# Moving the splits of q and k of the second batch of layer 1 from VectorE to GpSimd, behind three pairs of heads

### What is the reference?

```python
def _attn(x, w_qkv, b_qkv, w_proj, b_proj):
    qkv = (x @ w_qkv + b_qkv).reshape(b, n, 3, H, HD)
    q, k, v = ...                                   # each (b, H, n, HD)
    scores = jnp.einsum('bhnd,bhmd->bhnm', q, k) * HD ** (-0.5)
    attn = jax.nn.softmax(scores, axis=-1)
    out = jnp.einsum('bhnm,bhmd->bhnd', attn, v)
    return out.transpose(0, 2, 1, 3).reshape(b, n, d) @ w_proj + b_proj
x = x + gate_a * _attn(_modulate(_ln(x), shift_a, scale_a), ...)
h = gelu(_modulate(_ln(x), shift_f, scale_f) @ w_fc1 + b_fc1) @ w_fc2 + b_fc2
return x + gate_f * h
```

### What was edited?

The three passes over each of the three chunks of q and k of layer 1's second batch are done by GpSimd. It does chunk 0 in slot (0, 2), chunk 1 in slot (1, 0) and chunk 2 in slot (1, 2), each time behind the transfers of the maxima of the pair that it issues in that slot. VectorE does nothing for these chunks any more, and SyncE waits for GpSimd's signal before it stores a chunk. The same helper serves batch 1 of layer 0, where nothing changes.

```diff
+PART_SPLITS = (("slot", B, 0, 2), ("slot", B, 1, 0), ("slot", B, 1, 2))
...
                     for c in range(first, min(last, 3)):
-                        if n == 1:
-                            sp.wait_ge(qk_pool, c + 1)
+                        if n % B:
+                            sp.wait_ge(qk_pool, 3 * (n // B) + c + 1)
                         else:
                             sp.wait_ge(qk_split, 3 * max(n - 1, 0) + c + 1)
...
+            def split_part(n, c, copied):
+
+                rows = (P, P, 2 * NH)[c]
+                f, q = qkf[n][0:rows, c, :], qkp[n]
+                pool.wait_ge(t_free, copied)
+                link(G_.tensor_tensor(f, f, q[0:rows, c, 0, :], ALU.subtract))
+                link(G_.tensor_copy(q[0:rows, c, 1, :], f))
+                G_.tensor_tensor(q[0:rows, c, 2, :], f, q[0:rows, c, 1, :], ALU.subtract).then_inc(qk_pool, 1)
...
-            first_copied = T_AT[WHERE[("qkv", 0, 1, 0, QKV)]]
-            for c, rows in ((0, P), (1, P), (2, 2 * NH)):
-                f, q = qkf[1][0:rows, c, :], qkp[1]
-                pool.wait_ge(t_free, first_copied + c + 1)
-                link(G_.tensor_tensor(f, f, q[0:rows, c, 0, :], ALU.subtract))
-                link(G_.tensor_copy(q[0:rows, c, 1, :], f))
-                G_.tensor_tensor(q[0:rows, c, 2, :], f, q[0:rows, c, 1, :], ALU.subtract).then_inc(qk_pool, 1)
+            for c in range(3):
+                split_part(1, c, T_AT[WHERE[("qkv", 0, 1, 0, QKV)]] + c + 1)
...
                     if rest_of:
                         split_next()
+                if stage in PART_SPLITS:
+                    c = PART_SPLITS.index(stage)
+                    split_part(B + 1, c, T_AT[WHERE[("qkv", 1, 1, c, c + 1)]] + 1)
...
                     if n == B * L - 1:
-                        for c in chunks:
-                            beside.append(split_chunk(n, c, T_AT[i] + c - first + 1))
                         continue
```

### Where does the old version spend its time?

One profiled execution on the slowest core, in us unless ns is written; L12 is line 12 of the kernel. 1 busy time (PEld: TensorE's weight loads), 2 busy tenths in 40 slices (PEclk: granted clock), 3 DMA queues, 4 the chain that ended last, 5 costly groups with the idle time before them and its releaser, 6 DMA issues.

```text
span 405.8 us, 6383 instructions
## 1 busy us (share of the span) xinstructions
PE 353.0 (87%) x2087; PEld 156.6 (39%) x2087; DVE 297.2 (73%) x845; ACT 217.8 (54%) x441; POOL 108.9 (27%) x202
## 2 busy tenths in 40 slices
PE   8799979888878888999999987839898888887996
PEld 5445322222222333685846625503132222322555
DVE  7971888999998755273498166796989998972733
ACT  2344127798878765406154230236778887786330
POOL 5409995886554000000000001111144221110000
PEclk9899998999999998999999999977999999999999
DMA  7034763256313000000001430000342000000001
GB/s 192 9 83 106 184 132 77 74 152 186 90 36 93 3 0 2 0 2 1 2 0 41 117 107 0 2 0 0 83 121 65 2 3 0 3 0 2 1 2 58
DMA packets 20491, 20.62 MB, mean 51 GB/s; under 512 B 6613, under 2 KB 17322, under 8 KB 20458
## 3 DMA queue, kind: packets, MB, share of 16 engines
q1 hardware_dynamic: 14366, 17.23, 15.8%
q0 software_dynamic: 4448, 2.14, 2.8%
q10 hardware_dynamic: 1644, 0.85, 0.7%
HBM read 15.84 MB, written 4.14 MB: 49 GB/s over the span
## 4 chain that ended last, share of the span: by engine, by line
PE 48%; DVE 40%; issue 5%; DMA 3%; ACT 2%; SPq 1%; DVEq 0%; ACTq 0%
DVE nmax L1058 22%; PE bank L1422 11%; PE bank L1406 8%; PE bank L1280 6%; PE bank L1450 4%; PE bank L1432 3%; PE bank L1487 2%; PE bank L1409 2%; DVE hN L750 2%; DVE hN L790 2%; PE bank L1469 2%; ACT prob L1230 1%; DMA Qs<-mT 1%; PE bank L1363 1%; PE bank L1329 1%
## 5 line engine op out<-in xcount | busy, mean ns | idle before, releaser
L1058 DVE TENSOR_REDUCE nmax<-bank 128x1 f32<-128x512 f32 x256 | 162.8, 681 | 29.8 <-PE bank L1450 29.1
L1230 ACT ACTIVATE prob<-bank 128x512 f32<-128x512 f32 x256 | 133.4, 602 | 37.2 <-PE bank L1469 30.0
L1450 PE MATMUL bank<-Ks,Qs 54*128 54x512 bf16 x256 | 83.3, 390 | 22.5 <-DVE nmax L1058 19.9
L1469 PE MATMUL bank<-Qs,Ks 56*128 56x512 bf16 x256 | 83.4, 391 | 10.4 <-ACT prob L1230 6.1
L658 POOL DMA_DIRECT2D Qs<-mT x32 | 17.6, 552 | 204.2 <-ACT mT L1237 204.2
L1280 PE MATMUL bank<-prob,Va 128*32 128x512 f32 x512 | 71.5, 634 | 0.1
L1211 ACT ACTIVATE big<-bank 128x512 f32<-128x512 f32 (+1 forms) x46 | 27.4, 597 | 58.8 <-PE bank L1409 58.8
L1450 PEld LDWEIGHTS bank<-Ks,Qs 54*128 54x128 bf16 x256 | 19.6, 94 | 94.0 <-DVE nmax L1058 75.3
L1422 PE MATMUL bank<-w,big 128*128 128x144 f32 (+1 forms) x320 | 43.8, 303 | 2.2 <-DVE nmax L1058 2.2
L1422 PEld LDWEIGHTS bank<-w,big 128*128 128x128 f32 (+1 forms) x320 | 37.5, 189 | 7.6 <-DVE nmax L1058 2.8
L1406 PE MATMUL bank<-hTb,w 128*128 128x512 f32 x72 | 37.0, 595 | 0.0
(11 more groups left out here) (178 smaller groups left out, 443.9 us busy)
## 6 DMA issues: line engine op xcount, KB each, us to landing
qk_parts<-prob SPq DMA_DIRECT2D x8, 192.0 KB
mod<-modulation SPq DMA_DIRECT2D x5, 288.0 KB, 4.3
Ks<-qk_parts SPq DMA_DIRECT2D x12, 108.0 KB
Qs<-qk_parts SPq DMA_DIRECT2D x24, 54.0 KB
Qs<-qk_parts SPq DMA_DIRECT2D x36, 36.0 KB
w<-in_L_cond_w_dram SPq DMA_DIRECT2D x3, 432.0 KB, 4.2
w<-in_L_cond_w_dram SPq DMA_DIRECT2D x4, 288.0 KB, 3.3
qk_parts<-staged SPq DMA_DIRECT2D x4, 192.0 KB
```

The source lines that it names most:

```text
L1058: V.tensor_reduce(nmax[:, half, q * NT + tile:q * NT + tile + 1], bank[:, :], AX.X, ALU.max, negate=True).then_inc(s_free, 1)
L1230: A.activation(probs[:, k % 2, j ^ 1, :], bank[:, :], ACT.Exp, scale=SCALE).then_inc(t_free, 1)
L1450: M.matmul(bank[:, :], Qs[b][rows, p, tile * P:(tile + 1) * P], Ks[b][rows, p, :], start=True, stop=True).then_inc(s_full, 1)
L1469: M.matmul(bank[:, :], Ks[b][rows, p, k * P:(k + 1) * P], Qs[b][rows, p, :], start=True, stop=True).then_inc(t_full, 1)
```

### What were the times without the change?

| | |
|---|---|
| time, median of 3 runs | 412.06 us (409.19, 412.06, 434.77) |
| the profiled execution | 407.91 us, span 405.8 us |
| busy: PE, DVE, ACT, POOL | 353.0, 297.2, 217.8, 108.9 us |
| chain that ended last | PE 48%, DVE 40%, issue 5%, DMA 3% |
| VectorE row maxima (L1058) | 256 of 681 ns, 162.8 us |

### Did it help?

The edit cost 1.8% of the run time.

The changed kernel took 419.29 us in the median of 4 runs (413.43 to 422.86), against 411.19 us before; every ratio here is taken over undisturbed runs alone, and this one is 1.018, with a 95% interval of 1.012 to 1.025. So the kernel is slower, and whether by more than 2% stays open. Two of the four runs, at 422.33 and 422.86 us, had a mean granted clock of TensorE of 0.93, against 0.96 in the other two. In the profiled one the clock was low ahead of the change already (0.73 from 240 to 272 us).

A forecast was written before the change was run, and what follows sets the result against it. VectorE's row maxima were taken to bound the kernel from 298 us on; 5.6 us of wait, gain included, and 1.0 of clock make 6.6 us over 409 to 412, so 417.0 us, eight times in ten between 411.5 and 421.0.

The forecast's parts named there:

- What bounds the slots ahead: Between 282 and 292.35 us: taking 5 us of passes off VectorE frees only about 1 us by slot (1, 2).
- When the last chunk is ready: Slot (1, 2): GpSimd's maxima until 297.1 us, passes of 3.0 us, chunk ready at 300.2, first load 7.9 us later.
- The slack: Before slot (2, 2): the old loads landed 0 to 4.7 us early, put at 2.3; TensorE then stands about 5.6 us.
- The clock behind the gap: After the stall at slot (2, 2): TensorE at 1.2 GHz for about five microseconds, costing about 1 us over two slots.
- Nothing is given back: From 298 us to the end of layer 1's attention: VectorE's row maxima are the chain, so early losses stay.
- The sum: Whole kernel: a wait of 5.6 us at slot (2, 2) and 1.0 us of lower clock, or 6.6 us lost.

The follow-up runs named there:

- the larger set of runs: The changed kernel run once more, unedited, against the kernel before in the same runs: 414.84 us against 407.74 us, ratio 1.018.

### Why was the prediction right, and where its terms were off?

The main cause of the loss is the slot in which GpSimd gets the last chunk of q and k. The loads of slot (2, 2) wait for the stores of all three chunks. VectorE had ended the last chunk at 292.35 us. GpSimd, which first issues the maxima of slot (1, 2), ended it 7.2 us later, both counted from the same copy to hTa ahead of slot (0, 2), as are all later times below. TensorE stood 6.7 us at the first scores of slot (2, 2) "<-DMA Qs<-qk_parts". With this chunk alone moved, the kernel lost the same (ratio 1.021, a wait of 7.4 us); with all three moved but each split once it was copied, it was faster than before (ratio 0.995, a wait of 0.84 us). The prediction had this chain and its direction; the sizes of its terms were off, in part to both sides.

- **What bounds the slots ahead.** The prediction said that the passes removed from VectorE (5 us by its count, 5.4 measured) bring only 1 us, since the projections fill TensorE and ScalarE as well. Measured were 1.5 us by the output of slot (1, 2), and 1.4 us in the trace of the kernel that differs only by 60 small matmuls further on. The direction and the reason hold, as most of the removed time came back as idle time; the term was a third too small. In two profiles with a clock of 0.73 ahead of the change, giving chunks 0 and 1 to GpSimd as well as the last one moved that output by nothing (it came 20.66 us behind the copy in both), so there the gain is the last chunk's.
- **When the last chunk is ready.** Forecast were maxima first, then 3.0 us of passes, and a first load 7.9 us later (its 297.1 and 3.0 make 300.1, not 300.2). The passes took 3.1 us (297.76 to 300.83) and the load was 7.2 us later; the half microsecond more that had been gained explains most of the difference. GpSimd's speed has a small part in this: from the start of the first pass to the end of the third the last chunk takes it 1.2 us longer than VectorE (3.1 against 1.8), and the rest, 6.0 us, is waiting for its turn. The Trainium skill, in "GPSIMD Engine Reference", section 3.1, gives 1.96 for the ratio of an f32 two-input add of 2048 elements; for the subtraction of 512 here it was 1.7 (1.15 against 0.68 us), and the measurement decides.
- **The slack.** The loads of before had landed some time ahead of the scores that read them. The old trace only bounded this slack between 0 and 4.7 us, and 2.3 was taken. From the first load to the released scores the changed kernel needed 7.9 us; before, 9.9 us lay between the two. That makes 2.0 us, and the scores came 5.3 us later, forecast 5.6. The 7.9 us are the shortest of five traces, though, and with the 8.2 to 8.7 us of the other four the slack is 1.2 to 1.7 us. These are estimates, as no trace shows when the loads of before landed. By them 2.3 was 0.3 to 1.1 us too much. That 5.6 came so near to 5.3 is partly luck: the first load was 0.7 us earlier than forecast, and the slack smaller, and the two errors cancel in part.
- **The clock behind the gap.** This is the term that was most mis-sized: about 1 us over two slots was forecast and 1.8 us measured, all of it in slot (2, 2). With 60 small matmuls that kept TensorE busy through the gap the clock stayed up, and slot (2, 2) took 3.51 us from its first scores to its output, as before, in place of 5.32. How long the clock stays low came out right, about 5 us forecast and 5.4 from the first scores to 317.6 us, though the row that it was read from ended at 277 us with the clock still at 0.50. What these microseconds cost had been given without a working. The rows show why it is more: TensorE is busy for all of 315 to 317 us and VectorE, which sets the pace at the full clock, for 0.51 us of it. The Trainium skill says in "TensorE: Matmul & The Clock Gate", Part 1, that the clock has two states, 1.2 and 2.4 GHz; the trace agrees, with 0.50 and 1.00 in whole stretches and values between only where it changes.
- **Nothing is given back.** From the output of slot (2, 2) to the end the kernels need 96.57 us (before), 96.64 (changed) and 96.61 (all three chunks split once copied). The prediction had the maxima of VectorE as the chain from there on, so that what is lost at the wait stays lost, and that held to 0.1 us.

The sum, 5.6 and 1.0, or 6.6 us, stands against 5.3 and 1.8, or 7.1 us, in the traces and 7.1 us between the medians of the larger set of runs (414.84 and 407.74 us). The first median, 419.29 us, lies 2.3 us above the forecast of 417.0 us because two of its four runs had the lower mean clock of 0.93; the other two, 416.25 and 413.43 us, lie below the forecast. So the loss was forecast well, and how near a single time comes to 417.0 says little.

### What carries over to other kernels?

When work moves to an idle engine, look up who waits for its last piece and when, not how full the old engine was: here 5.4 us of VectorE time were worth 1.5, and the slot of one small chunk decided between a loss of 7 us and a small gain. A load that shows no wait still has a finite slack (1.2 to 2.0 us here, by estimate); bound it from the trace before anything is put ahead of it. And a wait of TensorE can be paid twice, once as the gap and once at half the clock behind it: the wait of 6.7 us cost 1.8 us more, while behind a wait of 0.84 us the clock stayed at 1.00. Small matmuls put into the gap kept the clock up, but what they gave back at the end was 0.9 us in one trace, and in the runs no more than the noise.

### What did the runs show of the hardware?

A GpSimd pass of 32 rows of 512 takes as long as one of 128 rows: 1.17, 0.60 and 1.15 us against 1.17, 0.61 and 1.16. VectorE's maxima, which read PSUM, ran beside GpSimd's passes at 0.68 us as without them. But a small operation of VectorE with two inputs in SBUF was held up. In the kernel with all three chunks split once copied, in the timelines of GpSimd and VectorE:

```profile
282.57 1.16 POOL L593 TENSOR_TENSOR big<-big 128x512 f32<-128x512 f32 x1 [1.25 <-ACT big L1186]
```

```profile
282.40 0.68 DVE L1064 TENSOR_REDUCE nmax<-bank 128x1 f32<-128x512 f32 x1
283.00 0.74 DVE L832 TENSOR_TENSOR mpart<-nmax,mpart 128x8 bf16<-128x8 f32 x1
283.67 1.28 DVE L1064 TENSOR_REDUCE nmax<-bank 128x1 f32<-128x512 f32 x2
```

The subtraction of 128x8 takes 158 ns in the median of its 32, and here 744 ns: it ended at 283.74 us, as GpSimd's subtraction did (283.73). The Trainium skill, "GPSIMD Engine Reference", section 8, says that the two engines contend where VectorE has two SBUF inputs; this row agrees. The kernel before has the same in layer 0, with the same operation on VectorE (median 155 ns) ending at 76.85 us and GpSimd's at 76.82:

```profile
76.08 0.74 POOL L582 TENSOR_TENSOR big<-big,wstk 99x288 f32<-99x288 f32 x1
76.11 0.74 DVE L824 TENSOR_TENSOR mpart<-nmax,mpart 128x8 bf16<-128x8 f32 x1
```

A cast with one input can be held up too. One of 128x8 on VectorE, of 160 ns in the median, took 0.41 us there beside a GpSimd subtraction, and ended at 46.78 us, within 0.03 us of it:

```profile
45.60 1.15 POOL L620 TENSOR_TENSOR staged<-staged 32x512 bf16<-32x512 f32 x1
...
46.37 0.41 DVE L820 CAST mpart<-nmax 128x8 bf16<-128x8 f32 x1
```

In the kernel with all three chunks split once copied the 0.6 us cost nothing that the end shows.
